# Four silu rows interleaved by element in the FFN of a two-layer decoder

### What is the reference?

```python
def act_quant(x):
    scale = 127.0 / jnp.clip(jnp.max(jnp.abs(x), axis=-1, keepdims=True), 1e-05)
    return jnp.clip(jnp.round(x * scale), -128, 127) / scale

h = bit_linear(x, w1)                                  # (4, 512, 1024)
h = depthwise_conv1d(h.transpose(0, 2, 1), conv_w, conv_b)
h = h.transpose(0, 2, 1)
h = jax.nn.silu(h)
return bit_linear(h, w2)                               # act_quant(h) @ ternary(w2)
```

### What does the change do?

The four rows of a group are stored interleaved by element: elements `t` of rows 4a to 4a+3 lie side by side in 16 bytes. The reduction now reads its 2,048 inputs of a partition in the order in which they are stored. The silu's output, the scaling's input and output (both engines) and the rounding's input step over 16 bytes from one element to the next. The rounded bf16 rows, the maxima, the amounts of work, the engines and the order of instructions are as they were.

```diff
-        hid = [carve(s, 0, KM, S) for s in range(SLOTS)]
+        hid4 = [carve(s, 0, KM // 4, 4 * S).rearrange("p a (t m) -> p a t m", m=4) for s in range(SLOTS)]
+        hid = [[hid4[s][:, m // 4, :, m % 4] for m in range(KM)] for s in range(SLOTS)]
...
-                        done(act.activation(hid[s][:, m - 1, :], gconv[s][:, (m - 1) % 4, :], ACT.Silu), "hid", s)
+                        done(act.activation(hid[s][m - 1], gconv[s][:, (m - 1) % 4, :], ACT.Silu), "hid", s)
...
-                    done(pool.tensor_tensor(hid[s][:, m, :], hid[s][:, m, :], colmax[s][:, 1, :], ALU.mult),
+                    done(pool.tensor_tensor(hid[s][m], hid[s][m], colmax[s][:, 1, :], ALU.mult),
                          "scaled", s)
...
                         n = st(vec.tensor_reduce(colmax[s][:, m // 4, :],
-                                                 hid[s][:, m - 3:m + 1, :].rearrange("p m t -> p t m"),
+                                                 hid4[s][:, m // 4],
                                                  AX, ALU.max, apply_absolute_value=True))
...
-                        n = st(vec.tensor_tensor(hid[s][:, m, :], hid[s][:, m, :], colmax[s][:, 1, :], ALU.mult))
+                        n = st(vec.tensor_tensor(hid[s][m], hid[s][m], colmax[s][:, 1, :], ALU.mult))
                         yield
                         wt(n)
-                    done(vec.tensor_scalar(hq[s][:, m, :], hid[s][:, m, :], MAGIC, -MAGIC, ALU.add, ALU.add), "hq", s)
+                    done(vec.tensor_scalar(hq[s][:, m, :], hid[s][m], MAGIC, -MAGIC, ALU.add, ALU.add), "hq", s)
```

### Where does the old version spend its time?

How to read it: one execution, slowest core, us unless ns; L and a number is a source line. 1 busy time by engine, 2 the same in 40 slices (tenths; PEclk the granted TensorE clock), 3 DMA queues, 4 the chain that set the end, 5 groups by cost and what they waited for, 6 DMA issues and landing times.

```text
span 505.5 us, 6040 instructions
## 1 busy us (share of the span) xinstructions
PE 405.7 (80%) x2064; PEld 315.5 (62%) x2064; DVE 375.2 (74%) x758; ACT 221.8 (44%) x378; POOL 196.2 (39%) x226
## 2 busy tenths in 40 slices
PE   2749998966797689999999878955265989799995
PEld 1627886644575557767876756742144867667884
DVE  2388769989999875767657669799989856467564
ACT  4413246323473147564455253746302535465534
POOL 4410546028246646400038184230367658300032
PEclk9959999876998899999999999878577999999999
DMA  5991100010000000000010100000000000000002
GB/s 157 233 305 50 43 0 1 1 42 1 1 0 0 1 0 1 1 2 0 1 43 1 43 1 1 0 0 1 0 1 0 1 0 2 0 0 1 1 1 85
DMA packets 17374, 12.92 MB, mean 26 GB/s; under 512 B 6759, under 2 KB 16320, under 8 KB 17344
## 3 DMA queue, kind: packets, MB, share of 16 engines
q1 hardware_dynamic: 16880, 12.32, 7.8%
q10 hardware_dynamic: 144, 0.20, 0.7%
q0 software_dynamic: 320, 0.02, 0.0%
HBM read 10.23 MB, written 2.10 MB: 24 GB/s over the span
## 4 chain that ended last, share of the span: by engine, by line
DVE 38%; PE 37%; POOL 10%; ACT 6%; issue 5%; DMA 3%; SPq 1%; POOLq 0%; ACTq 0%; DVEq 0%
PE bank L601 5%; DVE colmax L1360 5%; PE bank L745 5%; PE bank L763 4%; PE bank L636 4%; DVE pad L1351 3%; DVE stats L1238 3%; DVE pad L1355 3%; PE bank L583 3%; DVE arena L1386 3%; DVE arena L1305 3%; POOL arena L1084 3%; PE bank L617 2%; PE bank L753 2%; DVE arena L1383 2%
## 5 line engine op out<-in xcount | busy, mean ns | idle before, releaser
L999 POOL TENSOR_TENSOR rstd<-vareps,halfneg 128x2 f32<-128x2 f32 x48 | 36.4, 759 | 187.4 <-DVE vareps L1247 187.2
L1425 DVE TENSOR_REDUCE smax<-bank 128x8 f32<-128x512 f32 x32 | 21.9, 688 | 24.2 <-PE bank L745 24.0
L1412 DVE SCALAR_TENSOR_TENSOR arena<-pad,acs,arena 128x512 f32<-128x512 f32 x32 | 29.3, 917 | 13.1 <-POOL arena L1084 12.6
L617 PE MATMUL bank<-W_out_sb,arena 128*128 128x256 f32 x128 | 34.1, 416 | 5.6 <-ACT arena L936 5.6
L617 PE MATMUL bank<-w2q,arena 128*128 128x256 bf16 x128 | 22.2, 328 | 20.3 <-DVE arena L1386 20.3
L843 ACT ACTIVATE xn<-res,shift,rstd 128x256 f32<-128x256 f32 x32 | 19.1, 598 | 41.4 <-DVE shift L1231 41.1
L745 PE MATMUL bank<-kbd,arena 128*128 128x512 f32 x64 | 33.8, 618 | 0.2
L617 PEld LDWEIGHTS bank<-W_out_sb,arena 128*128 128x128 f32 x128 | 25.7, 208 | 12.0 <-ACT arena L936 7.3
L763 PEld LDWEIGHTS bank<-vbd,arena 128*128 128x128 f32 x256 | 31.5, 192 | 2.6 <-DVE arena L1439 1.3
L913 ACT ACTIVATE arena<-pad 128x512 f32<-128x512 f32 x32 | 20.0, 629 | 29.1 <-DVE pad L1355 29.0
L693 PE MATMUL bank<-xhi,w1q 128*128 128x512 f32 (+1 forms) x72 | 26.5, 455 | 6.8 <-DVE pad L1355 6.8
(11 more groups left out here) (188 smaller groups left out, 1098.0 us busy)
## 6 DMA issues: line engine op xcount, KB each, us to landing
xin<-in_x_dram SPq DMA_DIRECT2D x4, 512.0 KB, 3.6
arena<-in_L_ffn_w_dram SPq DMA_DIRECT2D x2, 1024.0 KB, 8.0
out_dram<-arena SPq DMA_DIRECT2D x8, 256.0 KB, 2.1
pad<-in_L_attn_W_in_dram SPq DMA_DIRECT2D x2, 512.0 KB, 6.4
arena<-in_L_attn_w_in_dram SPq DMA_DIRECT2D x2, 256.0 KB, 4.7
arena<-in_L_xattn_W_dram SPq DMA_DIRECT2D x1, 512.0 KB, 3.8
W_out_sb<-in_L_attn_W_out_dram SPq DMA_DIRECT2D x1, 512.0 KB, 6.0
arena<-in_dft_dram SPq DMA_DIRECT2D x2, 256.0 KB, 5.6
```

What stands on the lines that cost most here:

```text
L617: last = pe.matmul(p[tt // 2][:, tt % 2 * D:(tt % 2 + 1) * D], lhs[:, k, tt * P:(tt + 1) * P], weights[:, k, :], start=row is None and k = ...
L999: done(pool.tensor_tensor(rstd[s][:, 2 * h:2 * h + 2], vareps[s][:, 2 * h:2 * h + 2], halfneg[:, 0:2], ALU.pow), "rstd", s)
L1412: ins = vec.scalar_tensor_tensor(c, pad[s][:, j, 1 + tap:1 + tap + S], acs[:, j, tap:tap + 1], c, ALU.mult, ALU.add)
L1425: n = st(vec.tensor_reduce(smax[s][:, i % 2, :], p, AX, ALU.max))
```

### How long did it take before?

| what | value |
|---|---|
| median of 3 runs | 507.27 us (506.7 to 509.04) |
| span of the profiled execution | 505.5 us |
| TensorE matmul busy | 405.7 us (80%) |
| VectorE busy | 375.2 us (74%) |
| ScalarE busy | 221.8 us (44%) |
| GpSimd busy | 196.2 us (39%) |

### Did it help?

The edit cost 3.2% of the run time.

| | before | after |
|---|---|---|
| median | 507.27 us | 523.56 us (519.72 to 523.94) |
| ratio, 95% interval | | 1.0316 [1.0279, 1.0353] |
| span of the profiled execution | 505.5 us | 517.9 us |

The change made the kernel 3.2% slower, 16 us, outside the forecast range of 498 to 522 us. The five runs before lie between 504.98 and 509.04 us, and none of them reaches the five after. The profiled execution of the changed kernel is the shortest of its five, so the two traces differ by 12.4 us and not by 16.

What follows compares the result with a forecast made beforehand. The prediction took VectorE to bound the kernel where the change acts, with 38% of the chain of waits. Its terms summed as -10 + 6 + 2 + 4 + 1 = +3 us, giving 510 us, range 498 to 522.

Steps and rivals of the forecast that it cites:

- maximum in order: VectorE's column maximum: eight at 2.28 instead of 3.71 us save 11.5 us, about 10 us of it on the path.
- rounding, VectorE: VectorE's rounding: up to 0.5 us more in each of 32; at half the bound, 6 us on the path.
- scaling, VectorE: VectorE's scaling, 0.67 us at least: up to 0.25 us more in each of 16; 2 us booked on the path.
- scaling, GpSimd: GpSimd's scaling, 1.48 us in each of 16, may stretch by up to 1.6; 4 us booked of some 8.
- silu, ScalarE: The silu's 32 stores on ScalarE may add 0.2 us each, 6 us; 1 booked, since ScalarE mostly waits for VectorE.
- The rival that the step of 16 bytes costs the row-wise instructions next to nothing: Silu, scaling and rounding barely slow, so the maximum's saving stands nearly alone: about 499 us; faster by over 0.5%, chance 0.36.
- The rival of no effect: Groups of four, not distance, made the maximum slow; neither gain nor cost, 507 us; within 0.5%, chance 0.18.

### Why was the prediction wrong?

The main cause of the 16 us is VectorE's own rounding and scaling at a step of 16 bytes. On top of the maximum in order of storage, the rounding alone made strided cost 9.9 us (plus or minus 2.6), or 11.5 (plus or minus 1.9) against the same rounding of the same tensor in order, and VectorE's scaling alone made strided cost 9.2 us (plus or minus 1.6). Rounding and the scaling of both engines together cost 19.4 us (plus or minus 3.3), three times the 6.5 us that the maximum gives back. The silu's stores add 3 to 5 us; a share of GpSimd's scaling could not be told from zero.

The prediction summed five terms to 510 us, with a range up to 522. In us on the end:

| term | forecast | measured | how |
|---|---|---|---|
| maximum in order | -10 | -6.5 | that change alone: 499.19 us |
| rounding, VectorE | +6 | +9.9 | on top of it, the rounding alone strided: 510.28 us |
| scaling, VectorE | +2 | +9.2 | VectorE's scaling alone strided 507.4 us, in order 499.45 |
| scaling, GpSimd | +4 | +0.3 (plus or minus 3.5) | all scaling strided on top of the strided rounding, 519.31 against 510.28 us: +9.5; less VectorE's 9.2 |
| silu, ScalarE | +1 | +3.1 to +5.4 | put back in the changed kernel: 3.1 (plus or minus 3.2); added to the maximum: 5.4 (plus or minus 2.3) |

The directions were right in four terms, and the leaning to slower too; GpSimd's term can't be told from zero. The sizes failed, and four of the five errors point the same way. The rival that the step of 16 bytes costs the row-wise instructions next to nothing put the time at about 499 us. It falls, since the rounding went from 0.41 to 0.60 us undisturbed; but its price for the saving alone was good, as that kernel took 499.19 us.

**The scaling on VectorE is the step that failed most.** The prediction spread the whole old maximum over its 2,048 elements, 1.8 ns for each, and took 0.93 us as the most that a strided row of 512 could need. That bound lay below the time of the scaling with no GpSimd work beside it, which was 1.07 us against 0.68 before. So 0.25 us for each was taken as the most where 0.39 was due even undisturbed, and half of it was booked. Over all 16 scalings the mean went from 1.08 to 1.53 us, 7.2 us of work in place of the 2 booked. The same rows had a better price, the difference between the two reductions: 3,709 less 2,279 ns is 0.70 ns an element, 0.36 us for 512, which on top of the ordered 0.67 us gives 1.03. Whether the stepped store has a part in the little that is left, no run separates. For the rounding the same 0.36 us would have been too much, as it paid 0.19 undisturbed.

**The rounding was sized well for the instruction and badly for the path.** It grew by 0.24 us in the mean (636 to 881 ns), near the half of the bound that was booked. But I let a quarter of its 7.8 us of work vanish, because the chain named the rounding for only part of its busy time. The strided rounding by itself raised the end by at least its work. It is the last step ahead of TensorE's product: with the rounding alone strided, the matmuls of that product waited 22.8 us for it instead of 15.2.

**Work beside GpSimd got no term.** Before the change the 11 roundings with no GpSimd work beside them took 0.42 us and the 21 with it 0.75; after it 12 took 0.61 and 20 took 1.04. So the rounding grew by 0.19 us where it was free and by 0.29 beside GpSimd, whose own scaling had become longer too. The Trainium skill, in "SBUF — State Buffer", section "Who interferes with whom", says that VectorE's two-port instructions, which a tensor_scalar such as the rounding can be, and GpSimd's exclude each other for a whole instruction. The trace agrees for the longest roundings, 1.49 us before the change and 1.93 after: the first ended 0.28 us, the second 0.46 us behind the end of the GpSimd scaling that had started ahead of it.

**The silu** was given 0.2 us more and took 0.51 (629 to 1,136 ns), though it reads in order and only its stores step. ScalarE then needs 0.76 + 1.14 = 1.9 us for a row of the convolution, where VectorE needs 0.74 + 0.75 = 1.5; before, ScalarE's pair took 1.4. It became the slower side there, and VectorE's idle time ahead of the first tap and of the maximum rose from 2.3 to 6.9 us. That is 4.6 us, in line with the 3 to 5 us of the two runs, out of 16 us of added work. The first tap before, then ScalarE's first instruction of a row and VectorE's two taps after:

```profile
L1351 DVE SCALAR_TENSOR_TENSOR pad<-bank,fcs,pad 128x511 f32<-128x511 f32 x32 | 23.6, 743 | 1.1 <-ACT pad L908 1.0
```

```profile
L909 ACT ACTIVATE pad<-bank,fc,fcs 128x512 f32<-128x512 f32 x32 | 24.0, 758 | 11.3 <-PE bank L694 11.2
L1352 DVE SCALAR_TENSOR_TENSOR pad<-bank,fcs,pad 128x511 f32<-128x511 f32 x32 | 23.6, 744 | 3.2 <-ACT pad L909 3.1
L1356 DVE SCALAR_TENSOR_TENSOR pad<-bank,fcs,pad 128x511 f32<-128x511 f32 x32 | 23.7, 746 | 0.5
```

Reading the silu as the main cause, as I did after the result, was an error: with the silu back in plain rows the kernel still took 519.31 us.

**The gain** was right in its work, 11.5 us less, and too high on the end by 3.5 us. With the maximum alone made shorter, VectorE's busy time fell by 8.6 us and not by 11.5, since other instructions grew: the joining of the two rows of maxima, unchanged in itself, went from 2.7 to 3.8 us, as one of its four came to run beside GpSimd's scaling and took 1.75 us instead of 0.68. TensorE's share of the chain rose from 37% to 40%. An instruction's share of the chain tells how much of it lies there now, and not how much of a saving stays.

**GpSimd's scaling** grew by 1.3 times (1,479 to 1,876 ns) where the prediction allowed up to 1.6. It had 6.3 us more work, and no part of the 4 us booked for it on the end could be told from zero.

**The rival of no effect** said that groups of four elements and not the distance made the maximum slow. It falls: in stored order the same groups of four take 2.28 us, as long as one reduction of 2,048 elements to a single value.

Counting the passes over the data shows why the bargain was poor, though with durations known only after the runs: the old layout stepped far in one pass over the 16,384 elements of a partition, the new one in silu, scaling and rounding. Per element the maximum saved 0.70 ns (1,430 / 2,048), while the silu pays 0.99 (507 / 512), VectorE's scaling 0.88 (450 / 512) for its half, and the rounding 0.48 (245 / 512). On VectorE alone the passes come out at 7.2 + 7.8 - 11.5 = 3.5 us of group time more, and ScalarE gets 16 us on top. VectorE's whole busy time rose by more, 7.1 us (375.2 to 382.3), as unchanged instructions ran longer too, among them the joining of the two rows of maxima (2.7 to 4.1 us). The Trainium skill, in "SBUF — State Buffer", section "Specifications (TRN2)", has 16-byte lines and says that fewer than two accesses to a line lose bandwidth. This case agrees: each instruction that came to touch every line once slowed down, by 1.2 (GpSimd's scaling) to 1.8 times (the silu) in the shortest or steady ones, and the one that came to use whole lines became quick.

What stays open: the measured costs of rounding and scaling lie above the work that they add. For the rounding it is 9.9 us for 7.9 of work or, against the same tensor in order, 11.5 for 9.3; for the scaling 9.2, or 8.0 by the medians alone, for 5.6 + 1.6 with the rounding that took longer beside it. Where the rest comes from is not shown. Nor is it shown how much of the end hangs on TensorE's 3.9 us of longer matmuls in the second FFN stage, where the granted clock was 0.75 instead of 0.78. A kernel with only GpSimd's scaling strided was not run, so its share rests on a difference, and on the costs adding up.

### What carries over to other kernels?

A layout that lets one instruction read in order moves the stride to whoever writes and rereads the data: count the passes over each element, reads and writes apart, and price each at its own engine. Here the instructions that stand directly ahead of the stage's exit, rounding and VectorE's scaling, put their added time on the end whole, while of the 11.5 us saved on the maximum 6.5 stayed. Before booking a saving whole, ask which instructions move into its place and beside which other engine's work they then run.

### What did the runs show of the hardware that was not expected?

- A stepped store can cost as much as a stepped load: ScalarE's silu of 512 fp32 elements, read in order and written 16 bytes apart, took 1,136 ns instead of 629, 0.99 ns more an element. The maximum on VectorE, read 2,048 bytes apart and written in order, had cost 0.70 ns more an element.
- VectorE's rounding (fp32 to bf16, one tensor, only its input stepping) took 0.60 us for 512 elements instead of 0.41, still below the 0.67 us that the two-tensor scaling takes in order. The scaling, stepping on its input and its output, went to 1.06 us.
- A reduction did not lengthen beside GpSimd, a two-tensor instruction did: in the kernel before, the last maximum took 3.67 us while GpSimd's scalings ran, within the 3.60 to 3.86 us of all eight; with the shorter maximum the joining of two rows, 0.68 us elsewhere, came to run there and took 1.75 us.
- GpSimd's scaling, stepping on one of its two inputs and on its output, went from 1,447 to 1,900 ns in the median, 1.3 times. The Trainium skill, in "GPSIMD Engine Reference", section "Performance pitfalls for Q7 kernels", states for kernels of its own cores about half more time per element for reads with a step over 8 bytes; here, on a built-in multiply, it is less, and the measurement decides.
